# Relative key products of 128 columns with a GpSimd fill, and inverse denominators turned by four transposes, in an attention and FP4 feed-forward layer

**Profile.** How to read it: one execution, slowest core, us unless ns; L and a number is a source line. 1 busy time by engine, 2 the same in 40 slices (tenths; PEclk the granted TensorE clock), 3 DMA queues, 4 the chain that set the end, 5 groups by cost and what they waited for, 6 DMA issues and landing times. The chain is left out here.

```text
span 2324.9 us, 53033 instructions
## 1 busy us (share of the span) xinstructions
PE 2227.5 (96%) x21292; PEld 1164.9 (50%) x21292; DVE 1894.0 (81%) x3617; ACT 1437.4 (62%) x2720; POOL 600.0 (26%) x355
## 2 busy tenths in 40 slices
PE   6989999999999999999999999999999987999997
PEld 3514455554444444444555544444444435666665
DVE  5787888888888888888888888888888806999996
ACT  3406767667777676777677677777676762444442
POOL 5502222233332222222222333322222220111111
PEclk9959999999999999999999999999999998999998
DMA  5733433332333333433333332333333301111110
GB/s 156 195 104 90 132 97 95 99 99 86 94 95 98 106 107 104 114 93 95 96 100 95 95 99 86 95 94 95 109 98 93 99 18 45 48 47 45 45 45 21
DMA packets 275682, 210.68 MB, mean 91 GB/s; under 512 B 17058, under 2 KB 266628, under 8 KB 275332
## 3 DMA queue, kind: packets, MB, share of 16 engines
q1 hardware_dynamic: 274308, 203.37, 31.9%
q0 software_dynamic: 1152, 4.19, 0.6%
HBM read 113.35 MB, written 93.34 MB: 89 GB/s over the span
## 5 line engine op out<-in xcount | busy, mean ns | idle before, releaser
L1117 DVE TENSOR_REDUCE amax<-psA 128x1 f32<-128x512 f32 x2048 | 1296.4, 683 | 224.7 <-PE psA L826 212.3
L1084 ACT ACTIVATE probs<-psS 128x512 f32<-128x512 f32 x1792 | 942.0, 612 | 346.1 <-PE psS L934 341.7
L826 PE MATMUL psA<-keys,queries 96*128 96x512 bf16 x2048 | 737.8, 390 | 2.0 <-DVE amax L1117 1.9
L934 PE MATMUL psS<-queries,keys 102*128 102x512 bf16 (+7 forms) x2176 | 586.1, 342 | 1.0 <-issue 0.3
L848 PE MATMUL psC<-probs,vals 128*32 128x512 f32 (+7 forms) x4352 | 477.2, 524 | 3.3 <-ACT probs L1084 1.9
L784 POOL TENSOR_TENSOR band_probs<-band_probs,side 128x2048 f32<-128x2048 f32 x64 | 289.0, 4540 | 497.7 <-PE psC L946 497.7
L826 PEld LDWEIGHTS psA<-keys,queries 96*128 96x128 bf16 x2048 | 192.2, 98 | 335.9 <-DVE amax L1117 224.0
L934 PEld LDWEIGHTS psS<-queries,keys 102*128 102x128 bf16 (+1 forms) x2176 | 203.0, 97 | 219.1 <-ACT probs L1084 44.7
L1079 ACT ACTIVATE band_probs<-psS 128x512 f32<-128x512 f32 x256 | 153.5, 600 | 127.9 <-PE psS L923 127.7
L848 PEld LDWEIGHTS psC<-probs,vals 128*32 128x32 f32 (+1 forms) x4352 | 92.3, 102 | 192.0 <-ACT probs L1084 101.2
L1063 ACT COPY rel_scores<-psS 128x512 f32<-128x512 f32 x256 | 139.0, 606 | 42.8 <-PE psS L836 42.8
(11 more groups left out here) (161 smaller groups left out, 2014.6 us busy)
## 6 DMA issues: line engine op xcount, KB each, us to landing
rel_skew<-rel_scores SPq DMA_DIRECT2D x32, 2048.0 KB, 9.1
rel_near<-rel_skew SPq DMA_DIRECT2D x64, 1024.0 KB, 8.0
keys<-k_ring SPq DMA_DIRECT2D x48, 256.0 KB, 5.7
queries<-q_parts SPq DMA_DIRECT2D x192, 64.0 KB, 2.4
ctx_d<-rden SPq DMA_DIRECT2D x32, 256.0 KB, 2.3
ctx_in<-ctx_d SPq DMA_DIRECT2D x32, 256.0 KB, 2.7
q_parts<-parts SPq DMA_DIRECT2D x16, 384.0 KB, 3.0
k_ring<-parts SPq DMA_DIRECT2D x12, 384.0 KB, 3.3
```

Source lines behind the costliest of these rows:

```text
L826: t.matmul(small("M", m, n), qs[0:NR, qb, h, u * P:(u + 1) * P], keys[0:NR, par, h, c0:c0 + NQ], start=True, stop=True).then_inc(small_rea ...
L934: ins = t.matmul(bank[:, o:o + k], keys[0:nr, par, h, c0:c0 + P], qs[0:nr, qb, h, q0:q0 + k], start=True, stop=True, skip_group_check=True)
L1084: ins = a.activation(probs[:, n % 4, half], src, ACT.Exp)
L1117: v.reduce_max(amax[:, pair, k:k + 1], small("M", m, n), AX.X).then_inc(small_taken, 1)
```

**Timings so far.**

| | before |
|---|---|
| median of three runs | 2325.42 us |
| the profiled execution's own span | 2324.9 us |
| TensorE busy | 2227.5 us (96%) |
| VectorE busy | 1894.0 us (81%) |
| ScalarE busy | 1437.4 us (62%) |
| GpSimd busy | 600.0 us (26%) |
| L1063, ScalarE copies of relative scores (256 of 128x512) | 139.0 us, 606 ns each |
| L784, GpSimd multiply of 128x2048 (64) | 289.0 us, 4540 ns each |
| L770, GpSimd cast of 32x128 (32) | 9.0 us, 281 ns each |
| L923, TensorE idle until the shift's transfer landed | 6.4 us in all |
| relative scores to DRAM, issue to landing (32) | 9.1 us |
| diagonals from DRAM, issue to landing (64) | 8.0 us |

**Task.**

```python
dist = jnp.clip(idx[None, :] - idx[:, None], -R, R) + R        # R = 64
pe_k, pe_v = rel_emb_k[dist], rel_emb_v[dist]
q = q / jnp.sqrt(hd)
score = einsum('bhqd,bhkd->bhqk', q, k) + einsum('bhqd,qkd->bhqk', q, pe_k)
attn = softmax(score, axis=-1)
ctx = einsum('bhqk,bhkd->bhqd', attn, v) + einsum('bhqk,qkd->bhqd', attn, pe_v)
x = x + ctx @ W_out + b_out
x = x + ffn(layernorm(x))
```

**Modification.** Four things are changed. The relative rows hold 128 instead of 256 columns, so that a group (four products) fills one bank instead of two, and ScalarE copies it in one instruction instead of two. GpSimd writes columns 128 to 255 of `rel`, a copy of column 127, behind its mixing of the band; the transfer to DRAM waits for it, and its width is as before. The high near tile reads its diagonals from column 128 on, and takes three rows of the shift where it took three or six. The inverse denominators (`rcol`, 16 columns) are widened by ScalarE to 512 columns (`rwide`), which four transposes turn; before, 16 products with a broadcast column as weights did this. The bookkeeping of the bank ring is rewritten as a table (`SCORE`), in the same order.

```diff
-        self.rel_rows = sb("rel_rows", [NR, DREL], BF16)
+        self.rel_rows = sb("rel_rows", [NR, P], BF16)
...
-    r0 = SKEW - 1 + e * DREL
+    r0 = SKEW - 1 + e * P
...
             def turn_diagonals(m):
-                wait_alone(sp, passed, unit_done, halves_done(rel_half(m, RUNITS - 1) + 1))
+                wait_alone(sp, passed, rel_wide, (m + 1) * RUNITS)
                 sp.dma_start(skew_rows(dr.skew)[:, :, 0:DREL], rel[:]).then_inc(skew_out, 16)
...
+            def widen_rel(m, k):
+                wait_alone(pool, passed, unit_done, emptied("R", m, k))
+                pairs = slice(CH * k, CH * k + CH)
+                nc.gpsimd.tensor_copy(rel[:, pairs, P:DREL], rel[:, pairs, P - 1:P].broadcast_to([P, CH, DREL - P])).then_inc(rel_wide, 1)
...
                 cut_shift(it)
                 mix_band(g, it, qb)
+                if it < LAST:
+                    for k in range(RUNITS):
+                        widen_rel(it + 1, k)
...
             def rel_products(m, qb, k):
-                j = rel_half(m, k)
-                for i in range(4):
-                    if i % 2 == 0:
-                        pe.wait_ge(unit_done, j + i // 2 + 1)
-                    bank = psS[:, (j + i // 2) % SBANKS, :]
-                    ins = t.matmul(bank[:, (i % 2) * DREL:(i % 2 + 1) * DREL], qs[0:NR, qb, k, i * P:(i + 1) * P], c.rel_rows[:],
+                pe.wait_ge(unit_done, free("R", m, k))
+                for u in range(CH):
+                    ins = t.matmul(score("R", m, k)[:, u * P:(u + 1) * P], qs[0:NR, qb, k, u * P:(u + 1) * P], c.rel_rows[:],
                                    start=True, stop=True, skip_group_check=True)
-                    if i % 2:
-                        ins.then_inc(unit_ready, 1)
+                ins.then_inc(unit_ready, 1)
...
             def turn_back(it):
-                pe.wait_ge(small_taken, taken("D", it))
+                pe.wait_ge(rden_wide, it + 1)
                 slot_free("B", it)
                 for u in range(CH):
-                    for h in range(HG):
-                        ins = t.matmul(small("B", it)[32 * h:32 * h + 32, u * P:(u + 1) * P],
-                                       rcol[:, HG * u + h:HG * u + h + 1].broadcast_to([P, 32]), c.ident[:],
-                                       start=True, stop=True, skip_group_check=True)
+                    ins = t.transpose(small("B", it)[:, u * P:(u + 1) * P],
+                                      rwide[:, u * P:(u + 1) * P], c.ident[:])
...
-                        c0, nr = ring_col(tile), rows_of(tile)
+                        c0, nr = ring_col(tile), NRL if e else rows_of(tile)
...
+            def widen_inverses(it):
+                act.wait_ge(small_taken, taken("D", it))
+                if it:
+                    act.wait_ge(small_taken, taken("B", it - 1))
+                a.copy(rwide[:].rearrange("p (x r) -> p x r", r=32), rcol[:, :, None].broadcast_to([P, APAIRS, 32])).then_inc(rden_wide, 1)
...
             def copy_rel(m, k):
...
-                for half in range(2):
-                    j = rel_half(m, k) + half
-                    act.wait_ge(unit_ready, j + 1)
-                    x = 4 * k + 2 * half
-                    a.copy(rel[:, x:x + 2, :].rearrange("p x r -> p (x r)"), psS[:, j % SBANKS, :]).then_inc(unit_done, 1)
+                act.wait_ge(unit_ready, filled("R", m, k))
+                a.copy(rel[:, CH * k:CH * k + CH, 0:P], score("R", m, k).rearrange("p (x r) -> p x r", x=CH)).then_inc(unit_done, 1)
...
+                            if step == 2 and half == 2 and not first:
+                                widen_inverses(it - 1)
```

More of the change, by code:

```diff
@@ L154, in projections @@
         relT = sb("relT", [HD, 2 * R + 1])
-        diff = sb("rel_diff", [HD, DREL])
-        rres = sb("rel_res", [HD, 2, DREL])
-        prt = sb("rel_prt", [HD, 3, DREL], BF16)
+        diff = sb("rel_diff", [HD, P])
+        rres = sb("rel_res", [HD, 2, P])
+        prt = sb("rel_prt", [HD, 3, P], BF16)
         rv = sb("rv_rows", [P, 2, HD])
@@ L385, in relative_tables @@
                 dve.sem_inc(k_rel, 1)
-                ch.mark(v.memset(diff[:, DREL - 1:DREL], 0.0))
-                ch.mark(v.tensor_sub(diff[:, 0:P], relT[:, 1:P + 1], relT[:, 0:1].broadcast_to([HD, P])))
-                ch.link(v.tensor_sub(diff[:, P:DREL - 1], relT[:, 1:P], relT[:, last:last + 1].broadcast_to([HD, P - 1])))
+                ch.link(v.tensor_sub(diff[:], relT[:, 1:P + 1], relT[:, 0:1].broadcast_to([HD, P])))
                 ch.link(v.tensor_copy(prt[:, 0, :], diff[:]))
@@ L541 @@
 ROUND = APAIRS * APER
-RUNITS = APAIRS // 4
-SEQ = UNITS + RUNITS
+RUNITS = HG
 RSTEPS = (4, 5, 6, 7)
@@ L560, with score_slots, add, filled @@
 assert sum(RATE) == ROUND
[L563 to L575, removed]
-LAST = GRP * QB - 1
[L581 to L599, removed]
+LAST = GRP * QB - 1
+def score_slots():
+    slots = {}
+    def add(*key):
+        slots[key] = len(slots)
+    for k in range(RUNITS):
+        add("R", 0, k)
+    add("T", 0)
+    for it in range(LAST + 1):
+        for step in range(STEPS):
+            half = 0
+            for kind in ORDER[step]:
+                if kind == "S":
+                    add("S", it, 2 * step + half // 2, half % 2)
+                    half += 1
+                elif kind == "R" and it < LAST:
+                    add("R", it + 1, RSTEPS.index(step))
+                elif kind == "T" and it < LAST:
+                    add("T", it + 1)
+    return slots
+SCORE = score_slots()
+def filled(*key):
+    return SCORE[key] + 1
+def free(*key):
+    return SCORE[key] + 1
+def emptied(*key):
+    return SCORE[key] + 1 + SBANKS
 def small_slots():
@@ L642, in sb @@
             return ctx.enter_context(nc.sbuf_tensor(name, shape, dt))
-        (passed, skew_out, skew_in, edge_zeroed, shift_in, unit_ready,
+        (passed, skew_out, skew_in, edge_zeroed, shift_in, rel_wide, unit_ready,
          unit_done, pv_done, band_read, side_cut, band_mixed,
          m_edge, small_ready, small_taken, m_dve, m_pool, negm_ready, rel_max,
-         shift_ready, ctx_copied,
+         shift_ready, ctx_copied, rden_wide,
          ctx_out, w_set, w_dve) = semaphores(
             nc, ctx,
-            "passed skew_out skew_in edge_zeroed shift_in*4 unit_ready "
+            "passed skew_out skew_in edge_zeroed shift_in*4 rel_wide unit_ready "
             "unit_done pv_done band_read side_cut band_mixed m_edge small_ready small_taken m_dve m_pool negm_ready rel_max "
-            "shift_ready ctx_copied "
+            "shift_ready ctx_copied rden_wide "
             "ctx_out w_set w_dve")
@@ L662, in attention @@
         rcol = sb("rden_cols", [P, APAIRS])
+        rwide = sb("rden_wide", [P, NQ])
         negm = sb("negm", [P, 3, APAIRS])
@@ L672, in attention, with score @@
         block = ctx.enter_context(nc.Block())
+        def score(*key):
+            return psS[:, SCORE[key] % SBANKS, :]
         def small(*key):
@@ L719, in iteration @@
                 g1, qb1 = (g + 1, 0) if qb == QB - 1 else (g, qb + 1)
-                wait_alone(sp, passed, unit_ready, half_at(it, 0, 1) + 1)
+                wait_alone(sp, passed, unit_ready, filled("S", it, 0, 1))
                 if not (last and qb >= QB - 2):
@@ L766, in cut_shift @@
             def cut_shift(m):
-                wait_alone(pool, passed, unit_done, halves_done(turn_half(m)))
+                wait_alone(pool, passed, unit_done, emptied("T", m))
                 p = nc.gpsimd
@@ L798, in iteration @@
                 mix_band(g, it, qb)
+                if it < LAST:
+                    for k in range(RUNITS):
+                        widen_rel(it + 1, k)
+            for k in range(RUNITS):
+                widen_rel(0, k)
             for g in range(GRP):
@@ L829, in rel_products, with far_values @@
             def rel_products(m, qb, k):
-                j = rel_half(m, k)
-                for i in range(4):
-                    if i % 2 == 0:
-                        pe.wait_ge(unit_done, j + i // 2 + 1)
-                    bank = psS[:, (j + i // 2) % SBANKS, :]
-                    ins = t.matmul(bank[:, (i % 2) * DREL:(i % 2 + 1) * DREL], qs[0:NR, qb, k, i * P:(i + 1) * P], c.rel_rows[:],
+                pe.wait_ge(unit_done, free("R", m, k))
+                for u in range(CH):
+                    ins = t.matmul(score("R", m, k)[:, u * P:(u + 1) * P], qs[0:NR, qb, k, u * P:(u + 1) * P], c.rel_rows[:],
                                    start=True, stop=True, skip_group_check=True)
-                    if i % 2:
-                        ins.then_inc(unit_ready, 1)
-            def far_values(g, qb, step, ends=False):
-                pe.wait_ge(unit_done, halves_done(half_at(g * QB + qb, place(2 * step + 1, ends), 1)))
+                ins.then_inc(unit_ready, 1)
+            def far_values(g, qb, step):
+                pe.wait_ge(unit_done, emptied("S", g * QB + qb, 2 * step + 1, 1))
```

(60 more changed lines are left out.)

**Effect.** New time over old: 0.9831, so faster.

| | before | after |
|---|---|---|
| median | 2326.98 us (4 runs) | 2287.94 us (4 runs, 2285.61 to 2288.38) |
| ratio to before | | 0.9831, 95% interval 0.9817 to 0.9845 |
| the profiled execution's own span | 2324.9 us | 2286.1 us |
| TensorE busy | 2227.5 us | 2187.2 us (96%) |
| VectorE busy | 1894.0 us | 1897.4 us (83%) |

The change takes 39 us off, 1.7% of the time. The forecast was 2299 us.

What follows compares the result with a forecast made beforehand. TensorE was taken to bound the attention stage: 32 x 0.92 = 29 us, less 6 for the GpSimd chain, plus 2 for ScalarE, about 25 to 27 us off, so 2299 us, range 2281 to 2318.

Steps and rivals of the forecast that it cites:

- the inverse part: Turning the inverse denominators: 32 spreading instructions at 0.90 us become four transposes at 0.44; 0.46 us priced, 0.42 counted per iteration.
- the chain through GpSimd: In 16 edge iterations GpSimd's widening (0.6 to 1.1 us) precedes transfers, diagonals and shift; charged 0.4 us each, 6 us.
- TensorE as the bound: Attention stage: TensorE busy throughout at full clock; narrower relative groups save 0.21 us each, 0.84 per iteration.
- the full yield: Relative products 0.84 us plus inverse denominators 0.46: 1.30 us in each of 32 iterations, 42 us.
- The discount for VectorE: Relative groups: VectorE, not relieved, has only 1.1 of 14 us idle, so 0.5 of the 0.84 us counted.
- The path to a slower kernel: Widening takes 2 us, diagonals or shift land 2 us late every iteration: 35 us added, 2360 us; slower 0.07.
- ScalarE's relief: ScalarE sheds four copies of 0.6 us per iteration, which fills waits.
- The 2 us credited ahead of the first iteration: ScalarE's shed copies, ahead of the first iteration, are worth 2 us.

**Why the prediction was right, and where its terms were off.**

The cause of the gain is that TensorE bounds attention and got less to stream. The changed kernel's iteration is 1.2 us shorter on TensorE, 0.85 in the stretch of the relative products (from the first of the four groups to the work behind the last) and 0.35 at the inverse denominators, and 30 to 31 iterations of that are 37 us of the 39. With the relative part alone the kernel took 2300.9 us, with the inverse part alone 2313.6, against 2325.7 for the kernel before in the same runs; with only the dropped columns streamed again (each product given twice) it took 2319.6. The forecast of 2299 us was right in direction and mechanism and 11 us too high, since its largest deduction did not come. Its other misses were smaller and partly cancel: the chain through GpSimd was charged 2 to 4 us too much, and the inverse part was credited 2 to 3 us too much.

**TensorE as the bound: right.** Before, a group of four products of 256 columns took 0.44 us from start to start, after, one of 128 columns 0.23; the difference, four times per iteration, is the 0.84 that the forecast named as the full yield. The Trainium skill ("TensorE: Matmul & The Clock Gate", section "Wait — 56ns, not 53.3ns?") gives 55.6 ns from start to start for 128 columns at the full clock; this trace agrees, with 0.23 us for four.

**The discount for VectorE: wrong, and the largest miss.** The forecast counted 0.5 of the 0.84, because VectorE had only 1.1 of 14 us idle in that stretch. All of it came (10.37 to 9.51 us). A busy share of 91 to 92%, and 96% after, did not mean that TensorE waited: one more reduction of 0.68 us per iteration in that place left the kernel at 2288.9 us, and the stretch grew by 0.05 us. The reading that fits is that VectorE works behind TensorE through a ring of three banks, and where it falls behind it can catch up in the stretch that follows; the number of banks was not varied. The deduction would have needed a wait of TensorE itself in the rows. Between 600 and 1800 us the waits view has no wait of TensorE's products for VectorE, before or after. What it has is that the weight loads, which run ahead of the products, wait for VectorE's maxima (us in all, times, longest), about as much in both:

```profile
PEld psA L826 <- DVE amax L1117: 134.7, 219, 0.9
```

```profile
PEld psA L845 <- DVE amax L1139: 138.3, 226, 0.9
```

The 0.34 per iteration wrongly deducted are 11 us, the size of the whole error.

**The inverse part: 0.46 priced, 0.42 counted, 0.35 measured.** Four transposes were priced by the four that turn the denominators, at 0.44 us. Those stand before a product of full width; the new ones stand before value products with 17 or 32 columns of weights, which go four abreast into the four groups of 32 rows of a bank, and each change between such products and full-width ones costs time. Before the change, the 16 spreading products (32 instructions) were of this kind too, so that only their front paid (0.31 us for a product of 512 columns ahead of them instead of 0.22) and nothing their back. The timeline of TensorE before, with the product ahead of the 32 instructions:

```profile
953.72 0.38 PE L826 MATMUL psA<-keys,queries 96*128 96x512 bf16 x1
954.03 1.08 PE L873 MATMUL psA<-ident,rden_cols 128*32 128x128 f32 x32
```

The value products behind them begin at 954.93. After, the front is free (937.27 to 937.49, 0.22) and the back pays 0.19 (0.63 instead of 0.44). So the work from the product ahead to the value products went from 1.21 us to 0.85. A small number of weight columns is not by itself what costs. The transpose of the maxima has 32 columns too, but writes only the first 32 rows of its bank, and it stands between full-width products with nothing extra, 0.22 us ahead of it and 0.12 for itself:

```profile
934.12 0.38 PE L934 MATMUL psS<-queries,keys 99*128 99x512 bf16 x1
934.34 0.27 PE L856 MATMUL psS<-ident,negm 128*32 128x128 f32 x1
934.46 0.60 PE L826 MATMUL psA<-keys,queries 96*128 96x512 bf16 x2
```

The Trainium skill ("TensorEngine Tiling (Array Packing)", section "Key Properties") says that a change of tiling mode drains the engine; the trace agrees, with these 0.1 to 0.2 us where the products begin or end to go four abreast and none at the maxima. No run isolates it.

**The chain through GpSimd: rightly named, overpriced.** In the edge iterations (the first and last block of each group of heads, 16 in all) GpSimd zeroes a part of the diagonals before it cuts the shift, so that its fill of columns 128 to 255, the transfer to DRAM, the one back and the shift stand in a row. The fill takes 0.61 us per group. The forecast had 0.6 to 1.1; the two operations that it named give 1.1 by either, so that the low end, which came true, had no row behind it. The transfer to DRAM now starts 1.71 us behind the last relative group on TensorE instead of 1.20. The timeline before, with the work behind the last group and the transfer:

```profile
970.44 0.38 PE L826 MATMUL psA<-keys,queries 96*128 96x512 bf16 x1
...
971.64 0.38 SPq L700 DMA_DIRECT2D rel_skew<-rel_scores  x1
```

After, with that work, ScalarE's last copy, GpSimd's last fill and the transfer:

```profile
952.79 0.38 PE L845 MATMUL psA<-keys,queries 96*128 96x512 bf16 x1
...
953.05 0.58 ACT L1076 COPY rel_scores<-psS 128x512 f32<-128x512 f32 x1 [0.51 <-PE psS L852]
...
953.80 0.61 POOL L790 COPY rel_scores<-rel_scores 128x512 f32<-128x512 f32 x1 [1.30 <-ACT rel_scores L1076]
...
954.50 0.38 SPq L708 DMA_DIRECT2D rel_skew<-rel_scores  x1
```

The forecast charged 0.4 us in each of 16 edge iterations, 6 us. TensorE's idle time for the shift went from 6.4 to 7.9 us, and the segment that holds these waits, from the first product with the diagonals to the denominators' transposes, took 4 us more in all. Single traces differ by as much: with the inverse part alone, where the chain is as before, it took 2 us more. It is the one place where the change could have been made slow: with the last fill 1.8 us later the kernel took 2306.9 us, and the added waits all lay in the edge iterations. The path to a slower kernel that the forecast described would have needed the delay to reach every iteration, and it reaches half of them.

**ScalarE's relief: worth nothing in the iterations.** The forecast let it fill waits without a number of its own. With 0.63 us of other ScalarE work put back behind each copy the kernel took 2288.2 us. The 2 us credited ahead of the first iteration are borne out roughly: from the first matmul to the first turned maxima TensorE took 161.6 us before, 160.1 after, and 161.6 again with that ScalarE work put back, one trace each. Another 1.0 us is there at the first matmul already, where the change has nothing to do.

**What to carry to other kernels.**

Where an engine has no gaps, price a change by the distance between starts of the groups on that engine, and count it in full; deduct for another engine where the rows show the first one waiting for it, not for a high busy share alone, since a ring of buffers can let the other catch up. Price a group by one that has the same neighbours: where products that go four abreast meet full-width ones something is paid at each boundary, so replacing the former by the latter between others of the former adds one. And look for the iterations in which a chain through transfers is in series with other work, since a delay costs there nearly in full and, as long as the slack lasts, nothing elsewhere.

**What the runs showed of the hardware.**

- Full-width products beside products of 17 or 32 weight columns that go four abreast into the four groups of 32 rows of a bank: 0.09 us extra from a full-width product of 512 bf16 columns to such ones, 0.19 from float32 transposes. A 32-column transpose that writes only the first 32 rows pays nothing extra between full-width products. This is read from the neighbours in the traces; it was not isolated in a run.
- A run of VectorE reductions of 128x512 starts one every 0.61 us while each lasts 0.68, so counting durations overstates a full queue by a tenth. In the kernel with the added reduction, on VectorE's timeline, six take 3.75 us:

```profile
940.36 3.75 DVE L1140 TENSOR_REDUCE amax<-psA 128x1 f32<-128x512 f32 x6 [0.63 <-PE psA L846]
```

- GpSimd copies 128x512 float32 from one broadcast column per pair in 0.61 us in the median (mean 0.64), as fast as from a plain tile (0.61, mean 0.66 where such copies were added), and VectorE's reductions stay at 684 ns over the whole program (683 before).
